# Later weights and masks loaded and made during the first expert ranking, and the kept attention's first pass in groups of two

**Profiler page.** One profiled execution on the slowest core, in us unless ns is written; L12 is line 12 of the kernel. 1 busy time (PEld: TensorE's weight loads), 2 busy tenths in 40 slices (PEclk: granted clock), 3 DMA queues, 4 the chain that ended last, 5 costly groups with the idle time before them and its releaser, 6 DMA issues. The chain is left out here.

```text
span 3068.4 us, 38699 instructions
## 1 busy us (share of the span) xinstructions
PE 1961.3 (64%) x13382; PEld 878.8 (29%) x13382; DVE 1715.8 (56%) x3188; ACT 1241.4 (40%) x2357; POOL 914.5 (30%) x1210
## 2 busy tenths in 40 slices
PE   0349999999994047627942086532299999427923
PEld 0212222222224025415622054321122222315613
DVE  2659999999944821015835610136766766344863
ACT  0207888888880022204720032111056666114721
POOL 0100000000000047743900177712155542111952
PEclk9779999999996568867965597766599999757956
DMA  4251222212202013330010033334022222000000
GB/s 125 83 144 31 61 61 54 69 46 69 57 18 63 1 47 59 50 52 1 3 35 22 22 58 52 40 90 130 2 43 63 64 52 56 17 9 1 3 0 28
DMA packets 145786, 144.28 MB, mean 47 GB/s; under 512 B 27848, under 2 KB 99720, under 8 KB 145608
## 3 DMA queue, kind: packets, MB, share of 16 engines
q1 hardware_dynamic: 115912, 122.64, 14.4%
q0 software_dynamic: 29696, 19.33, 5.0%
HBM read 73.60 MB, written 67.77 MB: 46 GB/s over the span
## 5 line engine op out<-in xcount | busy, mean ns | idle before, releaser
L631 DVE TENSOR_REDUCE aa_partial<-aa_psA 128x1 f32<-128x1024 f32 x512 | 601.8, 1218 | 70.4 <-PE aa_psA L563 70.4
L674 ACT ACTIVATE aa_e<-aa_psS 128x512 f32<-128x512 f32 x1024 | 553.7, 597 | 184.6 <-PE aa_psS L580 183.3
L580 PE MATMUL aa_psS<-aa_qt,aa_kt 98*128 98x512 bf16 x1024 | 315.8, 385 | 3.9 <-ACT aa_e L674 3.9
L593 PE MATMUL aa_psO<-aa_e,aa_vh 128*32 128x512 f32 x2048 | 273.6, 606 | 0.5 <-ACT aa_ot L680 0.4
L2206 DVE TENSOR_REDUCE ca_partial<-ca_psA 128x2 f32<-128x784 f32 x256 | 237.0, 968 | 53.8 <-PE ca_psA L2073 53.8
L2265 ACT ACTIVATE ca_e<-ca_psS 128x512 f32<-128x512 f32 x384 | 219.9, 597 | 82.8 <-PE ca_psS L2090 68.6
L2013 POOL DMA_INDIRECT ca_g<-c_records,ca_idxT x192 | 182.1, 948 | 147.7 <-DVE ca_idxT L2201 76.8
L536 POOL COPY aa_vh<-aw_vtok 128x144 f32<-128x144 f32 x32 | 10.1, 317 | 678.1 <-PE aa_psO L593 678.0
L561 PE MATMUL aa_psA<-aa_kt,aa_qt 48*128 48x512 bf16 x512 | 160.4, 386 | 5.5 <-DVE aa_partial L631 5.5
L563 PE MATMUL aa_psA<-aa_kb,aa_qb 48*128 48x512 bf16 x512 | 160.5, 386 | 0.0
L2090 PE MATMUL ca_psS<-ca_qt,ca_kt 98*128 98x512 bf16 x384 | 143.6, 392 | 3.6 <-ACT ca_e L2265 3.2
(11 more groups left out here) (497 smaller groups left out, 3836.0 us busy)
## 6 DMA issues: line engine op xcount, KB each, us to landing
aa_qt<-a_q_parts SPq DMA_DIRECT2D x32, 384.0 KB
a_sums<-aa_ot SPq DMA_DIRECT2D x32, 256.0 KB, 2.1
c_sums<-ca_ot SPq DMA_DIRECT2D x32, 256.0 KB, 2.0
c_records<-cq_rec SPq DMA_DIRECT2D x4, 1600.0 KB, 6.7
a_q_parts<-ar_part SPq DMA_DIRECT2D x24, 256.0 KB
a_q_parts<-aq_part SPq DMA_DIRECT2D x24, 256.0 KB, 3.0
a_k_parts<-aq_part SPq DMA_DIRECT2D x24, 256.0 KB, 3.5
aa_kt<-a_k_parts SPq DMA_DIRECT2D x64, 96.0 KB
```

Of the source, the lines that this page charges most:

```text
L580: pe.matmul(psS[:, n % 3, :], kt[0:FULL_ROWS, u, r, t * P:(t + 1) * P], qt[0:FULL_ROWS, u, r, q * 512:(q + 1) * 512], start=True, stop=Tru ...
L593: ins = pe.matmul(psO[at:at + 32, :], vh[:, p % 2, TILES * r + t, :], e[:, (n + 2 * r + q) % RING, :], start=(t == 0), stop=(t == TILES - 1))
L631: dve.tensor_reduce(partial[:, p % 2, m:m + 1], psA[:, use % 2, :], AX.X, ALU.max, negate=True).then_inc(a_taken, 1)
L674: act.activation(e[:, n % RING, :], psS[:, n % 3, :], ACT.Exp).then_inc(e_ready, 1)
```

**Timings so far.**

- time, median of 3 (lowest to highest): 3070.55 us (3066.7 to 3088.94)
- the profiled execution: its time, its span: 3070.27 us, 3068.4 us
- busy: TensorE, VectorE, ScalarE, GpSimd: 64%, 56%, 40%, 30%
- mean granted clock of TensorE: 0.816 of full speed
- first ranking: work on VectorE: 1000.83 to 1089.98 us
- first expert: gathered rows turned by TensorE from: 1113.72 us
- kept attention: issue of its first weight load, first work of VectorE: 2014.11, 2017.62 us
- kept attention: reductions of the first pass on VectorE: 256, 0.97 us each, from 2218.6 to 2599.1 us

**Reference program.**

```python
x = x + softmax_attention_with_relative_bias(norm(x))      # L0_attn_a, 16 heads of 8
x = x + experts(norm(x))        # L0_ffn: each of 8 experts takes its 257 best tokens of a batch
x = x + retention(norm(x))      # L0_attn_b: scores * decay mask, group norm
x = x + experts(norm(x))
x = x + kept_attention(norm(x)) # L1_attn_a: softmax over 391 kept keys of a head
x = x + linear(norm(x))         # L1_ffn: x @ int4(kernel) + bias + x @ a @ b
x = x + rwkv(norm(x))           # L1_attn_b: masks from exp(-exp(time_decay))
x = x + linear(norm(x))
```

**Change tried.** A class `Later` holds the buffers of all these weights for the whole kernel. Its loads and the work on them are put into the blocks of the first expert layer (`f1`) alone; the loading blocks of the four later stages go, and `linear_weights` with them. In the kept attention the first pass's units are issued by two after blocks 3, 6 and 9, the keys and the leftover sums move to block 0, and the last sums of the pair before to block 3. The other attention is not touched.

```diff
+class Later:                      # buffers in the main stage
+    def sync(self, sp):           # 4 + 33 + 14 + 2 loads, one after the other
+        self.n_lw = load(sp, self.lw_got, [(self.k[:], i["L1_ffn_kernel"]), (self.lora_a[:], i["lora_aT"]),
+        ...
+        self.n_r = load(sp, self.r_got, [
+        ...
+        self.n_b = load(sp, self.b_got, [(self.b[k][:], i[f"L0_attn_b_{k}"]) for k in self.b]
+        ...
+        self.n_c = load(sp, self.c_got, [(self.c_w[:], i["L1_attn_a_W_attn"]), (self.c_wo[:], i["L1_attn_a_W_proj"])])
+        sp.wait_ge(self.lw_got, self.n_lw)
+        ...
+    def scalar(self, act):        # the exponentials of rwkv's masks, as before
+        ...
+    def gpsimd(self, pool):
+        ...
+        pool.wait_ge(self.max_ready, 1)
+        ch(pool.partition_all_reduce(self.mx[:, 1:2], self.mx[:, 0:1], P, bass.bass_isa.ReduceOp.max))
+        ...
+        pool.wait_ge(self.decays_ready, H + 3)
+        ch(pool.tensor_tensor(self.r_mask[:], self.r_mask[:], self.after[:].unsqueeze(1).broadcast_to([P, H, P]), ALU.mult))
+    def largest(self, dve):
+        dve.wait_ge(self.lw_got, 16 * 4)
+        dve.tensor_reduce(self.mx[:, 0:1], self.k[:], AX.X, ALU.max, apply_absolute_value=True).then_inc(self.max_ready, 1)
+    def tensor(self, pe, ps):
+        pe.wait_ge(self.lw_got, 16 * 4)
+        pe.matmul(ps, self.lora_a[:], self.lora_b[:], start=True, stop=True).then_inc(self.lora_ready, 1)
+        pe.wait_ge(self.dve_own, 7)
+    def vector(self, dve, ident, ps):   # quantises k, makes lin_w, adds the diagonal to 16 heads of r_mask
+        ...
# experts, ranking block
+                    if later is not None:
+                        later.largest(dve)
                     dve.wait_ge(w_ready, 1)
...
                     sp.dma_start(flip[:], i["flip"]).then_inc(got, 16)
+                    if later is not None:
+                        later.sync(sp)
                     sp.wait_ge(in_ready, 3)
# experts, expert block
+                    if later is not None:
+                        later.tensor(pe, psY[:, 0:D])
                     transposes(0, 0, True)
...
+                    if later is not None:
+                        later.vector(dve, env.ident[:], psY[:, 0:D])
                     turns(dve, body)
# kept_attention, TensorE
                     second_pass(p, c)
-                    if c == 0 and p + 2 < PAIRS:
-                        first_pass(p + 2, 0)
-                    if c == 2 and p >= 1:
+                    if c == 0 and p + 3 < PAIRS:
+                        keys(p + 3)
+                    if c == 0 and p >= 1:
+                        sums_left(p - 1)
+                    if c == 2 and p + 1 < PAIRS:
+                        turn_max(p + 1)
+                    if c in (3, 6, 9) and p + 2 < PAIRS:
+                        first_pass(p + 2, 2 * (c // 3) - 2)
+                        first_pass(p + 2, 2 * (c // 3) - 1)
+                    if c == 3 and p >= 1:
                         sums(p - 1, 2)
-                        sums_left(p - 1)
-                    if c == 3 and p + 3 < PAIRS:
-                        keys(p + 3)
-                    if c == 4 and p + 1 < PAIRS:
-                        turn_max(p + 1)
-                    if c in (5, 6, 8, 9, 10, 11) and p + 2 < PAIRS:
-                        first_pass(p + 2, {5: 1, 6: 2, 8: 3, 9: 4, 10: 5, 11: 6}[c])
-                    if c == 7:
+                    if c == 6:
                         sums(p, 0)
-                    if c == 11:
+                    if c == 9:
                         sums(p, 1)
+                    if c == 11 and p + 2 < PAIRS:
+                        first_pass(p + 2, 6)
                 second_pass_left(p)
# ScalarE
-                    act.wait_ge(av_done, BURSTS * (p - 1) + c // 4 + 1)
+                    act.wait_ge(av_done, BURSTS * (p - 1) + (1, 2, 4, 4)[c // 4])
```

More of the change, by code:

```diff
@@ L850, in build @@
         if first <= 2 <= stages:
-            experts(nc, env, i, "f1")
+            env.later = Later(nc, i, main)
+            experts(nc, env, i, "f1", env.later)
         if first <= 3 <= stages:
@@ L857, in build @@
             kept_softmax_block(nc, env, i)
-        if stages >= 6:
-            linear_weights(nc, env, i, main)
         if first <= 6 <= stages:
@@ L874, in _, with __init__ @@
                 sp.wait_ge(done, 16 * B)
-def experts(nc, env, i, name):
+class Later:
+    def __init__(self, nc, i, main):
+        self.i = i
+        self.b = {n: main.sb(f"b_{n}", [P, D]) for n in ("Wq", "Wk", "Wv", "Wo")}
+        self.cols = main.sb("b_cols", [P, 7])
+        self.bk, self.bv = main.sb("b_bk", [P, D]), main.sb("b_bv", [P, D])
+        self.b_mask = main.sb("b_mask", [P, 1, P])
+        self.tok_decay = main.sb("b_tok_decay", [P, 1])
+        self.b_key_decay = main.sb("b_key_decay", [P, D])
+        self.b_query_decay = main.sb("b_query_decay", [P, P])
+        self.c_w, self.c_wo = main.sb("c_w", [P, 3 * D]), main.sb("c_wo", [P, D])
+        self.lin_w, self.lin_b = main.sb("lin_w", [P, D]), main.sb("lin_b", [P, D])
+        self.k = main.sb("lw_k", [P, D])
+        self.lora_a, self.lora_b = main.sb("lw_a", [16, D]), main.sb("lw_b", [16, D])
+        self.mx = main.sb("lw_mx", [P, 4])
+        self.r = {n: main.sb(f"r_{n}", [P, D]) for n in ("WrT", "WkT", "WvT", "WgT", "WoT")}
+        self.maa = main.sb("r_maa", [P, 4])
+        self.hd = main.sb("r_hd", [P, 2, H])
+        self.hc = main.sb("r_hc", [P, 2])
+        self.lag, self.after, self.steps = main.sb("r_lag", [P, P]), main.sb("r_later", [P, P]), main.sb("r_steps", [P, 1])
+        self.r_query_decay = main.sb("r_query_decay", [P, P])
+        self.r_mask = main.sb("r_mask", [P, H, P])
+        self.r_key_decay = main.sb("r_key_decay", [P, H, HD])
+        self.ln_w, self.ln_b = main.sb("r_ln_w", [P, D]), main.sb("r_ln_b", [P, D])
+        names = ("r_got", "lw_got", "b_got", "c_got", "exp_ready", "rates_ready", "decays_ready", "pool_own", "max_ready",
+                 "scale_ready", "dve_own", "lora_ready")
+        (self.r_got, self.lw_got, self.b_got, self.c_got, self.exp_ready, self.rates_ready, self.decays_ready, self.pool_own,
+         self.max_ready, self.scale_ready, self.dve_own, self.lora_ready) = (main.sem("later_" + n) for n in names)
+    def sync(self, sp):
+        i = self.i
+        self.n_lw = load(sp, self.lw_got, [(self.k[:], i["L1_ffn_kernel"]), (self.lora_a[:], i["lora_aT"]),
+                                           (self.lora_b[:], i["L1_ffn_b"]),
+                                           (self.lin_b[:], i["L1_ffn_bias"].partition_broadcast(P))])
+        self.n_r = load(sp, self.r_got, [
+            (self.hd[:, 0, :], i["L1_attn_b_time_decay"].rearrange("h o -> (h o)").partition_broadcast(P)),
+            (self.hd[:, 1, :], i["L1_attn_b_time_faaaa"].rearrange("h o -> (h o)").partition_broadcast(P)),
+            (self.lag[:], i["lag"]), (self.after[:], i["later"]), (self.steps[:], column(i["steps"])),
+            (self.r_query_decay[:], i["ramp"].partition_broadcast(P))]
+            + [(self.hc[h * HD:(h + 1) * HD, 0:1], i["L1_attn_b_time_decay"][h:h + 1, :].rearrange(
+                "a b -> (a b)").partition_broadcast(HD)) for h in range(H)]
+            + [(self.r[k][:], i[k]) for k in self.r]
+            + [(self.maa[:, n:n + 1], i[f"L1_attn_b_time_maa_{k}"].rearrange("a b c -> c (a b)"))
+               for n, k in enumerate(("r", "k", "v", "g"))]
+            + [(self.ln_w[:], i["L1_attn_b_ln_w"].partition_broadcast(P)),
+               (self.ln_b[:], i["L1_attn_b_ln_b"].partition_broadcast(P))])
+        self.n_b = load(sp, self.b_got, [(self.b[k][:], i[f"L0_attn_b_{k}"]) for k in self.b]
+            + [(self.cols[:, k:k + 1], column(i[f"L0_attn_b_{v}"])) for k, v in enumerate(("bq", "bk", "bo", "gamma", "beta"))]
+            + [(self.bk[:], i["L0_attn_b_bk"].partition_broadcast(P)), (self.bv[:], i["L0_attn_b_bv"].partition_broadcast(P)),
+               (self.b_mask[:, 0, :], i["decay_mask"]), (self.tok_decay[:], column(i["decay_col"])),
+               (self.b_query_decay[:], i["decay_row"].partition_broadcast(P))])
+        self.n_c = load(sp, self.c_got, [(self.c_w[:], i["L1_attn_a_W_attn"]), (self.c_wo[:], i["L1_attn_a_W_proj"])])
+        sp.wait_ge(self.lw_got, self.n_lw)
+        sp.wait_ge(self.r_got, self.n_r)
+        sp.wait_ge(self.b_got, self.n_b)
+        sp.wait_ge(self.c_got, self.n_c)
+    N_R = 16 * (6 + H + 5 + 4 + 2)
+    def scalar(self, act):
+        act.wait_ge(self.r_got, self.N_R)
+        act.activation(self.hd[:, 0, :], self.hd[:, 0, :], ACT.Exp)
+        act.activation(self.hc[:, 0:1], self.hc[:, 0:1], ACT.Exp).then_inc(self.exp_ready, 1)
+        act.wait_ge(self.rates_ready, 2)
+        act.activation(self.hc[:, 1:2], self.hc[:, 0:1], ACT.Exp, scale=float(P)).then_inc(self.decays_ready, 1)
+        for h in range(H):
```

(113 more changed lines are left out.)

**After the run.** Change in run time: -2.9%.

The changed kernel took 2984.05 us (2981.99 to 2990.21, four runs) against 3072.38 us (3066.7 to 3088.94); the ratio is 0.9711, 95% interval 0.968 to 0.9742.

What follows compares the result with a forecast made beforehand. Waiting for weight loads and preparation bounds the gaps between stages, and TensorE's order of work bounds the kept attention; 3070.5 - 58 + 1.5 - 8 = 3006 us, between 2988 and 3022.

Steps and rivals of the forecast that it cites:

- the four gaps ahead of the later stages: Waits for weight loads before later stages: 16.5 + 28 + 10.3 + 3.5, about 58 us, to be removed.
- the first ranking: VectorE waits for the linear weight's load and takes its largest value before the ranking starts: about 1.5 us added.
- one turnover of stages: Between stages: each gap was to keep about 1.5 us.
- the foreseen wait for the linear weight: Before the first ranking: VectorE waits for this load and takes its largest value, together about 1.5 us.
- the step that failed: Kept attention: grouping TensorE's units by two should give back 0.25 us a step, 8 us over 32 steps.
- The strongest rival: Kept attention: TensorE waits 1.93 us in each of 32 steps; 62 us return, time near 3068; no separate chance given.
- The uncertain term: Kept attention: the gain from grouping units by two, 0.25 us a step, 8 us over 32 steps.

**Why the prediction was right in its direction and too small.**

The kernel got 2.9% faster for two reasons. The larger is that the loads and masks no longer stand in the gaps between stages: the gaps are 57.8 us shorter, and the first expert layer, which took the work over, is 3.5 us longer. The other is the new order of TensorE's work in the kept attention, 37.9 us, and that one had been sized at a fifth of its worth.

**The loads and masks.** The prediction took 58 us out of the four gaps ahead of the later stages and added 1.5 us for the first ranking. With the loads alone, the kept attention in its old order, the kernel took 3025.95 us against 3076.27 before, 50.3 us less (ratio interval 0.979 to 0.9882). In the trace of the whole change the gaps gave 57.8 us: 28.1 ahead of rwkv, 16.4 ahead of the linear stage, 10.2 and 3.1 ahead of retention and the kept attention. Each of the first two is now 1.56 us, one turnover of stages, as the prediction had it. The price in the first expert layer was 3.5 us, not 1.5. Of that, 1.1 us was the foreseen wait for the linear weight; 0.9 us is a copy of VectorE held up by GpSimd, 1.1 us a gather of GpSimd that ran late beside VectorE's additions, both told below, and 0.4 us is spread.

**The kept attention's order: the step that failed.** The prediction said that TensorE's order of work bounds the step, that it has "about 0.5 us of waits and a break at every lone unit", and then put 0.25 us a step, 8 us in all, on it. (A step handles one pair of heads. Its first pass makes eight units of scores, whose maxima VectorE takes from two buffers; its second pass makes twelve score blocks. A break is a change from one kind of matmul to another.) The mechanism was right, but the term was not worked out from the trace, and it is smaller than the waits alone that the same sentence names: the step fell by 1.34 us, from 11.99 to 10.65, and the time from the kept attention's first reduction to its last by 37.9 us. With the loads moved and the kept attention's order put back, the step was 11.98 us again, so all of it is the order's. The difference, 30 us, is more than the whole miss of 22.

What the 1.34 us are made of:

- 0.52 us are waits of TensorE for VectorE's maxima. In the old order four units came close together at the end of a step, and two of them found both buffers full. With the maxima taken over half the columns, the old order's step fell to 11.47 us, by just that much, and the new order's did not move from 10.65.
- 0.8 us are breaks. A score block starts 0.22 us after a block but holds TensorE for 0.32 if anything else follows; a unit 0.17 and 0.27. The change leaves eight breaks fewer in a step, at 0.10 us each. With the units put apart again and all else of the new order kept, the step rose to 11.44 us, of which 0.6 are six such breaks and 0.16 a new wait of the keys.

Most of this could be read before: the waits stand in TensorE's timeline as two late starts, and the one place in a step where a block followed a block shows their 0.22 us. Waits and blocks' breaks make 1.0 us, over 28 steady steps some 29 us. The units' share could not be read: no unit followed a unit closer than 0.59 us in the kernel before, and the 0.17 us stands first in the changed kernel's trace. With it the sum is 1.3 us x 28, about 37 us, and the forecast would have been 2977 us; with the 2 us more that the first expert layer cost and the 4 us of other stretches, 2983.

**The other side.** The strongest rival was that a pair of units, which needs both score buffers, waits for two reductions (1.93 us) in each step. It didn't come about, since the same edit put a set of sums and three blocks between two pairs, 1.00 and 0.75 us, and with the pair's own time VectorE has emptied the buffers by then: in the new order no pair starts late, and halving VectorE's work took nothing off the step. It was close, and in that partly luck: VectorE was done with the second buffer at 2386.63, and the pair's second unit started in it at 2386.75; in the next pair the margin was 0.13 us.

**The range.** It was 34 us wide, 18 us below the forecast and 16 above. The uncertain term was named, but its upper bound, all breaks and waits gone, was never worked out.

On the breaks, the Trainium skill ("TensorE: Matmul & The Clock Gate", the section on the mechanism of packing) says that a weight load overlaps matmuls in flight where the row groups differ or the load goes to the background weights. The trace agrees in that a block's load after a block ran beside the block before (0.21 us ahead of its own matmul). At a change of kind the load started with its own matmul, and a break costs about as much as one load of these shapes (0.09 to 0.10 us); that the load is what the break costs is an inference, and no run here separates it.

**What to carry to other kernels.**

Where one engine's order of work bounds a loop, write down the distance between starts for every pair of neighbouring instructions: the difference between "same kind follows" and "another kind follows" times the number of breaks, plus the late starts, is the price of the order, and it can be summed before the change as far as the trace holds both kinds of neighbours. Here grouping cost no wait because VectorE had emptied the buffers before the next pair: the long work went between the pairs. Loads and small computations that stand at a barrier belong under a long stretch of another engine, but look there for work of VectorE and GpSimd that will meet.

**What the runs showed of the hardware that had not been expected.**

A VectorE instruction can be held up until an instruction of GpSimd ends. GpSimd's product over the rwkv mask ran 4.49 us in the ranking, and a copy of 24 columns that took VectorE 0.17 us before (1025.71) took 1.07 and ended with it, at 1027.41 against 1027.38; the rounds' searches beside it kept their times. In all five kernels with the moved loads that copy ended 0.02 to 0.03 us after the product, whenever it had begun (it took 0.55 to 1.07 us). Timelines of GpSimd and VectorE, changed kernel:

```profile
1022.89 4.49 POOL L963 TENSOR_TENSOR main_r_mask<-main_r_mask,main_r_later 128x2048 f32<-128x2048 f32 x1
```

```profile
1025.44 0.67 DVE L1125 MATCH_REPLACE8 f1k_work<-f1k_top,f1k_work 64x512 f32<-64x512 f32 x1
1026.34 1.07 DVE L1127 COPY f1k_best<-f1k_top 64x24 f32 x1 [0.24 <-DVE f1k_work L1125]
```

VectorE's sixteen additions to the mask's diagonals (1104.10 to 1108.39) stood beside the first expert's gathers, and one gather, the fourth, took GpSimd 2.06 us in place of 0.95, in each of the five kernels:

```profile
1104.10 4.29 DVE L987 SCALAR_TENSOR_TENSOR main_r_mask<-main_ident,main_r_hd,main_r_mask 128x128 f32<-128x128 f32 x16
```

```profile
1105.90 0.95 POOL L1287 DMA_INDIRECT f1e_g<-f_normed,f1e_ie  x1 [0.30 <-issue]
1107.16 2.06 POOL L1287 DMA_INDIRECT f1e_g<-f_normed,f1e_ie  x1 [0.30 <-issue]
1109.52 0.95 POOL L1287 DMA_INDIRECT f1e_g<-f_normed,f1e_ie  x1 [0.30 <-issue]
```

The Trainium skill ("SBUF — State Buffer", the section on the two separate sides) says that VectorE and GpSimd share one pair of ports under an exclusive lock, held for the whole instruction. The copy agrees, with 0.9 us lost on VectorE. The 1.1 us on GpSimd may have the same cause, but the rows don't show it: each addition lasted 0.35 us at most, the gather ended 0.83 us after the last of them, and only one gather of those beside the additions was late.
